# Adding tile pairs of the distance stage with accumulating DMAs

### What is the reference?

```python
def _L0_conv_ref(x, W):                      # W: 128 filters x 128 channels x 3 x 3
    P, ho, wo = _patches(x)                  # 3x3 patches, padding 1: (16, 1152, 784)
    Wc = W.reshape(F, -1)                    # (128, 1152)
    ...
    neg_l1 = -sum(abs(Wc[None, :, :, None] - P[:, None, :, :]), axis=2)
    ...
x = x + _L0_conv_ref(_gn(x), L0_conv_W)      # _gn: group norm over 32 groups
x = _L1_conv_ref(x, ...)                     # two quantized 3x3 convolutions
# layers 2 and 3 work on the 784 positions as tokens
```

### Which lines change?

All 32 filters of each group have taps 4 and 1 added ahead of TensorE, which makes 128 pairs and 256 steps. Both parts of a pair are now plain relu tiles, each made by whichever of ScalarE and VectorE the cost assigns, in a buffer of its own (`pair`, three pairs deep). They are made in the step three ahead of the one in which TensorE takes their sum. GpSimd then starts one DMA for each pair, from on-chip memory to on-chip memory, that adds the second tile (128 x 1568 float32, 784 KB) onto the first, and TensorE waits for its semaphore. The ring is three steps deep instead of four. The constant that corrects the merged form goes away.

```diff
-TAPS = 9; RING = 4; ROUND = 1.5 * 2.0 ** 23; LEVELS = 15.0
+TAPS = 9; RING = 3; ROUND = 1.5 * 2.0 ** 23; LEVELS = 15.0
-MERGED = 18; TAP_A, TAP_B = 4, 1
-FIRST_MERGED = 14
+TAP_A, TAP_B = 4, 1
+SUMS = 3
+AHEAD = 3
+FIRST_SUM = 8
-VEC_COST = lambda tap: 0.176 + area(tap) / 1920
-ACT_COST = lambda tap: 0.202 + area(tap) / 1200
-MERGE_COST = 2.07
+VEC_COST = lambda where: 0.146 + area(where) / 1920
+ACT_COST = lambda where: 0.237 + area(where) / 1200
...
-    steps = 9 * 32 - MERGED
+    steps = 8 * 32
...
+        at = {FIRST_SUM + int((r + g / 4) * (steps - FIRST_SUM - 6) / 32): r for r in range(32)}
...
+        parts.append([(n, part, tap, 4 * r + g, assign(FULL)) for n, (at, g, r) in enumerate(sums) if at - AHEAD == s for part, tap in enumerate((TAP_A, TAP_B))])
...
-        ring = sb("ring", [128, RING, 4, 2 * T])
+        ring = sb("ring", [128, RING, 4, 2 * T]); pair = sb("pair", [128, SUMS, 2, 2 * T])
...
 # GpSimd, behind its setup
+            for n, (at, g, r) in enumerate(SUM_AT):
+                ...
+                wait(pool, s_tv, VEC_SUM[n])
+                wait(pool, s_ta, ACT_SUM[n])
+                pool.dma_start(out=pair[:, n % SUMS, 0, :], in_=pair[:, n % SUMS, 1, :], accum_op=ALU.add).then_inc(s_summed[n % SUMS], 16)
 # TensorE, in step s
                         wait(pe, s_tv, VEC_UP[s])
                         wait(pe, s_ta, ACT_UP[s])
+                        for n, (at, _, _) in enumerate(SUM_AT):
+                            if at == s: pe.wait_ge(s_summed[n % SUMS], 16 * (n // SUMS + 1))
...
+                                tile = pair[:, SUM_AT.index((s, g, r)) % SUMS, 0, :] if kind == "sum" else ring[:, s % RING, g, :]
 # ScalarE, in step s, behind its tiles of the ring
+                        for n, part, tap, f, e in PARTS[s]:
+                            if e == "act":
+                                if n >= SUMS: act.wait_ge(s_free, SUM_AT[n - SUMS][0] + 1)
+                                act.activation(packed(pair[:, n % SUMS, part, :], FULL), window(xn, tap, FULL), ACT.Relu, bias=w0_neg[:, tap, f:f + 1]).then_inc(s_ta, 1)
 # VectorE, in step s, behind its tiles of the ring
-                            if kind == "merged":
-
-                                wait(dve, s_ta, ACT_UP[s])
-                                for im in range(2):
-                                    half = plane(ring[:, s % RING, g, T * im:T * (im + 1)])
-                                    dve.scalar_tensor_tensor(out=half, in0=xn[...], scalar=w0[:, TAP_B, 4 * r + g:4 * r + g + 1], in1=half, op0=ALU.max, op1=ALU.add).then_inc(s_tv, 1)
+                        for n, part, tap, f, e in PARTS[s]:
+                            if e == "vec":
+                                if n >= SUMS: dve.wait_ge(s_free, SUM_AT[n - SUMS][0] + 1)
+                                dve.tensor_scalar(packed(pair[:, n % SUMS, part, :], FULL), window(xn, tap, FULL), w0[:, tap, f:f + 1], 0.0, ALU.subtract, ALU.max).then_inc(s_tv, 1)
```

More of the change, by code:

```diff
@@ L36, with area @@
 FULL = ((0, HW), (0, HW))
-def area(tap):
-    (y0, y1), (x0, x1) = inside(tap)
+def area(where):
+    (y0, y1), (x0, x1) = where
     return 2 * (y1 - y0) * (x1 - x0)
-VEC_COST = lambda tap: 0.176 + area(tap) / 1920
-ACT_COST = lambda tap: 0.202 + area(tap) / 1200
-MERGE_COST = 2.07
+VEC_COST = lambda where: 0.146 + area(where) / 1920
+ACT_COST = lambda where: 0.237 + area(where) / 1200
 BLOCKED = T // 128 * 128
@@ L55, in distance_steps, with assign @@
 def distance_steps():
-    steps = 9 * 32 - MERGED
+    steps = 8 * 32
     groups = []
     for g in range(4):
[L60 to L66, removed]
-    for s in range(steps):
[L68 to L81, removed]
+        at = {FIRST_SUM + int((r + g / 4) * (steps - FIRST_SUM - 6) / 32): r for r in range(32)}
+        assert len(at) == 32
+        single = iter([(t, r) for t in range(TAPS) for r in range(32) if t not in (TAP_A, TAP_B)])
+        groups.append([("sum", None, at[s]) if s in at else ("single",) + next(single) for s in range(steps)])
+    sums = [(s, g, groups[g][s][2]) for s in range(steps) for g in range(4) if groups[g][s][0] == "sum"]
+    tiles, parts = [], []
+    spent = dict(vec=0.0, act=0.0)
+    def assign(where):
+        e = "vec" if spent["vec"] + VEC_COST(where) <= spent["act"] + ACT_COST(where) else "act"
+        spent[e] += VEC_COST(where) if e == "vec" else ACT_COST(where)
+        return e
+    for s in range(steps):
+        spent["vec"] += EXTRA_VEC.get(s, 0); spent["act"] += EXTRA_ACT.get(s, 0)
+        tiles.append([groups[g][s] + (None if groups[g][s][0] == "sum" else assign(inside(groups[g][s][1])),) for g in range(4)])
+        parts.append([(n, part, tap, 4 * r + g, assign(FULL)) for n, (at, g, r) in enumerate(sums) if at - AHEAD == s for part, tap in enumerate((TAP_A, TAP_B))])
+    return tiles, parts, sums
 AT_X1 = 2
@@ L97, with counts @@
 EXTRA_ACT = {AT_W["tanh"]: 4.4, AT_W["bn_std"]: 2.0}
-DISTANCE = distance_steps()
+DISTANCE, PARTS, SUM_AT = distance_steps()
 NSTEP = len(DISTANCE)
[L100 to L103, removed]
+def counts(engine):
+    tiles, sums, n = [], {}, 0
+    for step, parts in zip(DISTANCE, PARTS):
+        n += sum(e == engine for _, _, _, e in step)
+        tiles.append(n)
+        for k, _, _, _, e in parts:
+            n += e == engine
+            sums[k] = n
+    return tiles, sums
+VEC_UP, VEC_SUM = counts("vec")
+ACT_UP, ACT_SUM = counts("act")
 class Shared:
@@ L126, in conv_layers @@
         w0 = sb("w0", [128, TAPS, 128]); w0_neg = sb("w0_neg", [128, TAPS, 128])
-        w0_sum = sb("w0_sum", [128, 1]); w0_tap = sb("w0_tap", [128, 1]); pads = sb("pads", [128, 15]); minus_half = sb("minus_half", [128, 128])
+        w0_sum = sb("w0_sum", [128, 1]); pads = sb("pads", [128, 15]); minus_half = sb("minus_half", [128, 128])
         wq1 = sb("wq1", [128, TAPS, 128]); wq1r = sb("wq1r", [128, TAPS, 128], F32R); wq2 = sb("wq2", [128, TAPS, 128]); wq2b = sb("wq2b", [128, TAPS, 128], BF16)
@@ L141, in conv_layers @@
         x_hi = sb("x_hi", [128, 2, PW, PW], F32R); x_lo = sb("x_lo", [128, 2, PW, PW], F32R); xq = sb("xq", [128, 2, PW, PW], BF16)
-        late = sb("late", [128, 2 * 2 * T])
-        act1, tmp = (late[:, 2 * T * i:2 * T * (i + 1)].rearrange("p (c t) -> p c t", c=4) for i in range(2))
+        act1, tmp = (ring[:, 0, i, :].rearrange("p (c t) -> p c t", c=4) for i in range(2))
         mixu, x1o = sh.mixu, sh.proj
@@ L152, in conv_layers @@
         s_gdev = sem("group_dev_ready"); s_gvar = sem("group_var_ready"); s_gstd = sem("group_std_ready"); s_xn = sem("xn_ready")
-        s_pool = sem("pool_chain"); s_tv = sem("tiles_vec"); s_ta = sem("tiles_act"); s_free = sem("ring_free"); s_xs = sem("x_shifted"); s_border = sem("border_done"); s_box = sem("box_ready")
+        s_summed = [sem(f"summed{i}") for i in range(SUMS)]; s_pool = sem("pool_chain"); s_tv = sem("tiles_vec"); s_ta = sem("tiles_act"); s_free = sem("ring_free"); s_xs = sem("x_shifted"); s_border = sem("border_done"); s_box = sem("box_ready")
         s_acc = sem("distance_ready"); s_x1 = sem("x1_ready"); s_v = sem("vec_chain")
         s_c1 = sem("conv1_ready"); s_a1 = sem("act1_ready"); s_q = sem("quant_ready"); s_c2 = sem("conv2_ready"); s_o = sem("xout_ready"); s_tld = sem("token_weights_loaded"); s_cst = sem("token_constants"); s_hi = sem("x_high_ready"); s_lo = sem("x_low_ready")
-        s_w0 = sem("w0_loaded"); s_w0r = sem("w0_rows_loaded"); s_ws = sem("w0_sums_ready"); s_bnv = sem("bn_var_ready"); s_wready = sem("weights_ready"); s_bstd = sem("bn_std_ready"); s_wact = sem("weights_act_neg")
+        s_w0 = sem("w0_loaded"); s_w0r = sem("w0_rows_loaded"); s_bnv = sem("bn_var_ready"); s_wready = sem("weights_ready"); s_bstd = sem("bn_std_ready"); s_wact = sem("weights_act_neg")
         s_accr = sem("conv2_read")
@@ L219, in _ @@
             pool.memset(xq[:, :, :, :], 0.0).then_inc(s_pool, 1)
-            pool.wait_ge(s_vs, 2)
-            pool.partition_all_reduce(wmax_all[:, :], wmax[:, :], 128, RMAX).then_inc(s_mxa, 1)
             ident, vhot, causal6, lower = sh.ident, sh.vhot, sh.causal6, sh.lower
@@ L240, in _ @@
                 pool.affine_select(out=quarter, in_=quarter, compare_op=ALU.is_ge, fill=0.0, base=127 * q, pattern=[[1, 4], [4, 32]], channel_multiplier=-4).then_inc(s_cst, 1)
+            reduced = False
+            for n, (at, g, r) in enumerate(SUM_AT):
+                if not reduced and at - AHEAD > AT_W["max"] + 4:
+                    pool.wait_ge(s_vs, 2)
+                    pool.partition_all_reduce(wmax_all[:, :], wmax[:, :], 128, RMAX).then_inc(s_mxa, 1)
+                    reduced = True
+                wait(pool, s_tv, VEC_SUM[n])
+                wait(pool, s_ta, ACT_SUM[n])
+                pool.dma_start(out=pair[:, n % SUMS, 0, :], in_=pair[:, n % SUMS, 1, :], accum_op=ALU.add).then_inc(s_summed[n % SUMS], 16)
         @block.tensor
@@ L291, in body @@
                                 kind, tap, r, _ = step[g]
```

(27 more changed lines are left out.)

### What did one profiled run look like?

How to read it: one execution, slowest core, us unless ns; L and a number is a source line. 1 busy time by engine, 2 the same in 40 slices (tenths; PEclk the granted TensorE clock), 3 DMA queues, 4 the chain that set the end, 5 groups by cost and what they waited for, 6 DMA issues and landing times. The chain is left out here.

```text
span 1783.1 us, 36702 instructions; the slowest of 8 cores (1777.8 to 1783.1 us)
## 1 busy us (share of the span) xinstructions
PE 1490.2 (84%) x15828; PEld 886.0 (50%) x15828; DVE 1410.9 (79%) x2591; ACT 1427.0 (80%) x1154; POOL 147.2 (8%) x140
## 2 busy tenths in 40 slices
PE   6999999999999999946656666777787999986999
PEld 2455655445556454631132222233343668865888
DVE  7999999999999999848899998978858963453111
ACT  7999999999999999808979988999998972220223
POOL 1040000000000000010000000000001533310111
PEclk9999999999999999977979878898888999997999
DMA  4000000000000000000001010011110122421345
GB/s 109 2 1 2 1 2 1 2 1 2 2 1 1 2 1 1 2 24 24 25 25 49 25 48 25 25 36 37 36 34 22 50 63 76 120 81 32 109 116 148
DMA packets 71328, 60.87 MB, mean 34 GB/s; under 512 B 6648, under 2 KB 65920, under 8 KB 71168
## 3 DMA queue, kind: packets, MB, share of 16 engines
q1 hardware_dynamic: 71168, 58.54, 11.7%
HBM read 49.33 MB, written 9.19 MB: 33 GB/s over the span
## 5 line engine op out<-in xcount | busy, mean ns | idle before, releaser
L295 PE MATMUL c_acc<-c_ring,c_onehot 128*32 128x378 f32 (+3 forms) x8640 | 701.7, 480 | 40.2 <-DVE c_ring L569 31.6
L350 ACT ACTIVATE c_ring<-c_xn,c_w_neg 128x1458 f32<-128x1458 f32 (+2 forms) x498 | 726.8, 1666 | 3.7 <-PE c_acc L295 2.1
L295 PEld LDWEIGHTS c_acc<-c_ring,c_onehot 128*32 128x32 f32 x8640 | 384.2, 110 | 357.0 <-issue 146.7
L561 DVE TENSOR_SCALAR c_ring<-c_xn,c_w 128x1458 f32<-128x1458 f32 (+2 forms) x582 | 534.9, 992 | 0.4
L1260 ACT ACTIVATE t_ring<-t_ring 128x3136 f32<-128x3136 f32 (+40 forms) x270 | 481.4, 1831 | 40.0 <-DVE t_ring L1555 37.6
L1555 DVE TENSOR_SCALAR t_ring<-proj 128x300 f32<-128x300 f32 (+55 forms) x1091 | 432.5, 471 | 32.5 <-PE t_psS L1160 24.1
L1160 PE MATMUL t_psS<-t_ring,vhot 128*32 128x144 f32 (+36 forms) x4608 | 343.1, 439 | 122.8 <-ACT t_ring L1260 91.5
L1160 PEld LDWEIGHTS t_psS<-t_ring,vhot 128*32 128x32 f32 x4608 | 129.5, 119 | 335.5 <-issue 161.2
L1243 ACT ACTIVATE t_filter_work<-t_psC,sg 128x392 f32<-128x392 f32 x128 | 75.0, 586 | 175.1 <-PE t_psC L1115 175.0
L569 DVE SCALAR_TENSOR_TENSOR c_ring<-c_xn,c_w,c_ring 128x784 f32<-128x784 f32 x144 | 142.6, 1032 | 35.1 <-ACT c_ring L350 34.2
L1115 PE MATMUL t_psC<-t_toep_lo,t_U_hi 128*128 128x392 f32 (+3 forms) x384 | 125.5, 327 | 0.1
(11 more groups left out here) (247 smaller groups left out, 762.2 us busy)
## 6 DMA issues: line engine op xcount, KB each, us to landing
t_filter_work<-in_toep_dram SPq DMA_DIRECT2D x32, 393.0 KB, 3.3
t_filter_work<-mix_scratch SPq DMA_DIRECT2D x64, 192.0 KB, 2.6
mix_scratch<-t_filter_work SPq DMA_DIRECT2D x32, 256.0 KB, 2.8
t_filter_work<-in_toep_dram SPq DMA_DIRECT2D x32, 197.0 KB, 3.1
t_filter_work<-in_mp_dram SPq DMA_DIRECT2D x16, 256.0 KB, 3.6
t_filter_work<-in_mm_dram SPq DMA_DIRECT2D x16, 256.0 KB, 3.8
t_filter_work<-mix_scratch SPq DMA_DIRECT2D x64, 64.0 KB, 1.8
c_xin<-in_x_dram SPq DMA_DIRECT2D x1, 784.0 KB, 6.7
```

Of the source, the lines that this page charges most:

```text
L295: mm = pe.matmul(plane(acc[32 * g:32 * g + 32, ch, 0:HALF])[:, top - ROWS * h:end - ROWS * h, x0:x1], onehot[:, 31 - r:63 - r], ring[:, s ...
L350: ins = act.activation(packed(ring[:, s % RING, g, :], where), window(xn, tap, where), ACT.Relu, bias=w0_neg[:, tap, 4 * r + g:4 * r + g + 1])
L561: dve.tensor_scalar(packed(ring[:, s % RING, g, :], inside(tap)), window(xn, tap, inside(tap)), w0[:, tap, 4 * r + g:4 * r + g + 1], 0.0, ...
```

### How long did it take before?

| quantity | value |
|---|---|
| time, median of 3 runs | 1783.61 us |
| the profiled execution, its own time | 1784.82 us |
| its span, slowest of 8 cores | 1783.1 us (cores 1777.8 to 1783.1) |
| busy over the whole span: TensorE, VectorE, ScalarE, GpSimd | 84%, 79%, 80%, 8% |
| first and last ScalarE tile of the distance stage | 15.3 and 747.6 us |
| last matmul of the distance stage starts | 756.0 us |

### Did it help?

Run time went up by 4.9%.

The changed kernel takes 1876.62 us (median of 4 runs, 1853.97 to 1879.48) against 1783.55 us before (median of 4 runs): a ratio of 1.0489 with a 95% interval of 1.0445 to 1.0533. The change makes the kernel 93 us slower.

What follows compares the result with a forecast made beforehand. ScalarE was taken to bound the distance stage, TensorE close behind. A gain of 50 to 65 us, less about 20 us for waits and slowing, left roughly 40 us: 1743 us, range 1718 to 1845 us.

Steps and rivals of the forecast that it cites:

- Without hindrance the stage falls from 741 to 676-690 us: Distance stage: 1152 equal tiles balanced between VectorE and ScalarE shorten it, a gain of 50 to 65 us.
- A sum takes up to 4.9 us of all DMA engines, inside the period of 5.2 us: Distance stage, 128 accumulating DMAs: if adding reads both tiles, 1.57 MB at 323 GB/s take 4.9 us, one per 5.2 us.
- A sum lands after 9 us, and 9.4 us are free: barely enough: Distance stage: six steps (15.6 us) hold making the parts (3.6), the DMA and one TensorE step (2.6).
- Some waits of TensorE and some slowing of VectorE while GpSimd prepares DMAs, together about 20 us: Distance stage: waits for sums and slower VectorE take about 20 us of the gain, leaving roughly 40 us.
- The other side: sums land after 13 us, because GpSimd is held up beside a busy VectorE: 1861 us: Distance stage: late sums make six steps take 19.2 us, the stage 819 us, kernel about 1861 us; slower had chance 0.35.

### Why was the prediction wrong?

The prediction said 1743 us, in a range of 1718 to 1845 us, and the time was 1876.6 us. The main cause of the loss is that VectorE's relu tiles, tensor_scalar instructions on float32 data in on-chip memory, keep GpSimd from preparing the accumulating DMAs. GpSimd's DMA instruction takes 0.86 us when nothing holds it and 1.25 us in the median of the changed kernel, but 8 to 14 times a core one is stuck for 8.6 to 13.3 us, until VectorE pauses or turns to another kind of instruction, and TensorE stands still for lack of the sum. With VectorE's tiles replaced by instructions of about the same length that handle half as many elements, and the DMAs untouched, the kernel took 1724.9 us (with tensor_reduce; 1730.6 us with an instruction that reads two tiles), one run each; with the tiles as they are, 1876.6 us. In the changed kernel 469 DMA instructions of the eight cores started with at least 9 us of unbroken VectorE work still ahead, and 87 of them took over 8 us; in the two kernels with other tiles 348 and 168 did, and none took over 2.1 us. When VectorE only had to wait, once a step, until GpSimd had begun the sums of two steps ago, it took 1765.0 us, faster than the 1783.6 us before the change.

Point by point:

- *Without hindrance the stage falls from 741 to 676-690 us.* Right: 678 us on all cores where the sums were left out, and 1724 us for the kernel. VectorE made 700 tiles, where 697 were reckoned. ScalarE's full load was the bound, and 46 fewer tiles on it (452 for 498) and no merging on VectorE are worth 60 us.
- *A sum takes up to 4.9 us of all DMA engines, inside the period of 5.2 us.* It was 4.0 us (the queue's 27.3% of 1876.3 us, over 128 sums). Adding does cost twice what copying does: where SyncE issued a plain copy of one tile in place of each sum, the DMA engines were busy for 0.38 of a stage of 678 us, or 2.0 us each. But it fits.
- *A sum lands after 9 us, and 9.4 us are free: barely enough.* The median was 7.7 us in the changed kernel and 6.3 to 6.4 us where GpSimd was not held up, with which TensorE waited 8 to 11 us for sums in the whole stage. The slack was sufficient, and was not where most of the time went: with a sixteenth of the bytes in each sum the stage still lasted 775 us or more.
- *Some waits of TensorE and some slowing of VectorE while GpSimd prepares DMAs, together about 20 us.* This is the step that failed, in size and in who holds up whom. VectorE was not slowed: its tiles of 1568 elements took 1030 ns, against 1032 before. GpSimd was held up by it, and with the idling of TensorE behind it this cost 114 to 156 us a core over the 678 us of the stage without sums, in place of 20.
- *The other side: sums land after 13 us, because GpSimd is held up beside a busy VectorE: 1861 us.* Of the two causes named there, a second read and GpSimd's delay, the second was the true one. That 1861 us is 16 us from the time measured is in part luck, as the shape differs: it had every sum land after 13 us, whereas most came in time, and some were later by 10 us, up to 17.2 us to landing. It was given a chance of 0.35 where the profile already had VectorE at 0.92 us for a tile of some 1500 elements, that is, in the form of instruction that matters, and busy for 190.36 us of 200 between 500 and 700 us.

Why one stall costs so much follows from the feedback in it. Once GpSimd is stuck, it gets through in most cases only when VectorE pauses; VectorE pauses mostly when the buffers are full, and they stay full when TensorE has stopped for want of the sum. In one stall on the slowest core VectorE ran for 18.6 us without a break, and GpSimd's instruction took 11.15 us of it. TensorE, by then at a halt for 3.0 us, still had to wait 5.3 us for the transfer, and its matmuls took 860 instead of 490 ns for some 6 us more, with a granted clock of 0.50.

The Trainium skill, page "SBUF — State Buffer", section "SBUF: two separate sides", states that a DMA issued from GpSimd has its descriptors written by GpSimd's cores, and that a VectorE instruction in a two-port mode locks them out of the port pair that both share, until about 115 ns behind its end. This case's trace agrees on the end: that long instruction ended 0.12 us after VectorE's last tile. It differs on the length: GpSimd stayed shut out across a dozen VectorE instructions in a row, not one. The Trainium skill's page "VectorE: DVE Perf Modes", section "The perf-mode tier table (the rule you actually need)", gives tensor_scalar on float32 twice the rate of tensor_tensor and tensor_reduce; the traces agree, with 1568 elements in 1030 ns against 784 in 962 ns for tensor_reduce, and 756 in 1002 ns for the scalar_tensor_tensor that stood in for an instruction with two inputs.

The Trainium skill's page "SBUF — State Buffer", section "Who interferes with whom", states that tensor_reduce never takes the shared pair on trn2, and that an instruction with two inputs in on-chip memory is in the way only of a GpSimd instruction that reads there. The runs agree on tensor_reduce, beside which the longest DMA instruction was 2.1 us. Beside the two-input tiles it was 1.2 us, which fits the other statement if preparing a DMA reads nothing there; no run shows that by itself.

It stays open why most of GpSimd's DMA instructions get through within one or two tiles of an unbroken run of VectorE (ten in a row between 390 and 446 us on core 3) while about one in twelve (87 of 1024 on the eight cores) takes over 8 us. The moment of the start does not decide it: three instructions on core 3 that started 0.38 us into a tile of VectorE took 0.86, 1.62 and 11.84 us. No run isolated what does.

### What carries over to other kernels?

Before work is moved to DMAs that GpSimd issues, look at what VectorE runs beside them: float32 tensor_scalar at its double rate (1.5 elements per ns here), back to back, can hold up a 0.86 us instruction for 12 us. If the move is worth it, give GpSimd an opening: here one semaphore wait of VectorE per step, for a mark that GpSimd sets behind each DMA, turned a loss of 93 us into a gain of 19 us; where the transfer needs no arithmetic, let another engine's queue issue it, which left the whole gain of 60 us. Price such a step by its longest instruction and not only by its median, and ask whether the engine that holds it up stops only when the result is already late.

### What did the hardware show beyond that?

- An accumulating DMA of 784 KB between on-chip buffers landed after 5.8 us at best and 6.3 us in the median, a plain copy of the same bytes after 3.5 us; in the shares of the DMA engines it cost twice as much (0.73 of a stage of 719 us against 0.38 of 678 us, or 4.1 and 2.0 us each). The windows of the stage in the kernel where VectorE waits once a step for GpSimd, and in the one with the plain copy (length, busy time of TensorE, weight loads, VectorE, ScalarE, GpSimd, then granted clock, share of the DMA engines, GB/s):

```profile
17.00:736.00 719.00, 675.57 (x8199) 395.24 (x8200) 676.43 (x769) 669.81 (x461) 187.06 (x257) 1.00 0.73 146
```

```profile
18.00:696.00 678.00, 661.87 (x8192) 402.64 (x8196) 667.42 (x769) 665.23 (x460) 1.68 (x1) 1.00 0.38 155
```

- Preparing a DMA of 128 rows costs GpSimd 0.86 us whether each row has 6272 or 392 bytes (its shortest instruction was 852 and 859 ns).
- A halt of TensorE of 8.3 us was followed by matmuls at half the clock, 860 ns in place of 490, for some 6 us: over the whole stage of the slowest core its matmuls were busy for 28 us longer than without sums, beside 126 us more of idling.
